# Inverse roots by logarithm and exponential on ScalarE instead of square root and reciprocal

## What was changed

Ahead of the first exponential, ScalarE loads one table set that is named in the program and holds both functions. The root becomes two activations, the logarithm of variance plus epsilon and the exponential of minus one half of it, the second of which waits for the first; it writes the inverse root where the reciprocal wrote it. VectorE's reciprocal goes; the Newton step starts at the exponential's semaphore, after the one-hot of the routing. The order of the rest is kept.

```diff
@@ -223,7 +223,7 @@
             "silu_ready", "transposed", "c_copied", "w_copied", "scales", "products", "mod_ready", "wv_ready",
             "shift_ready", "cleared", "setup_done", "split_hi", "split_lo", "zeroed",
             "b_ps", "w1_copied", "w2_copied", "yT_ready", "yt_ps",
-            "ln_var", "ln_sd", "ln_ready", "z1", "z2", "h_ready", "hT_ps", "hT_ready", "qk_ps", "v_ps",
+            "ln_var", "ln_log", "ln_root", "ln_ready", "z1", "z2", "h_ready", "hT_ps", "hT_ready", "qk_ps", "v_ps",
             "q_ready", "k_ready", "v_ready", "s_ps", "a_ready", "u_ps", "m_ready", "o_ps", "o_read",
             "h2_ready", "h2_copied", "h2T_ps", "h2T_ready", "lg_ps", "t_ready", "rk_ps", "pos_ready",
             "dve", "cum_ready", "cnt_ps", "tab_cols", "tab_ps", "pads_ready", "pads_in", "table_ready",
@@ -434,6 +434,7 @@
             act.dma_start(small[:], c_small).then_inc(S["small_in"], 16)
             act.dma_start(gateS[:], row(gate).broadcast_to((P, 1))).then_inc(S["small_in"], 16)
 
+            act.preload_act_table_set("natural_log_exp_and_others")
             act.wait_ge(S["c_in"], 16)
             act.activation(cS[:, 1, :], cS[:, 0, :], ACT.Exp, scale=-1.0).then_inc(S["exp_c"], 1)
             act.wait_ge(S["small_in"], 32)
@@ -442,7 +443,9 @@
             def norm_roots(n):
                 at = norm_columns(n)
                 act.wait_ge(S["ln_var"], n + 1)
-                act.activation(rs[:, n % 2, 0, at], mv[:, at, 1], ACT.Sqrt, bias=eps).then_inc(S["ln_sd"], 1)
+                act.activation(rs[:, n % 2, 0, at], mv[:, at, 1], ACT.Ln, bias=eps).then_inc(S["ln_log"], 1)
+                act.wait_ge(S["ln_log"], n + 1)
+                act.activation(rs[:, n % 2, 1, at], rs[:, n % 2, 0, at], ACT.Exp, scale=-0.5).then_inc(S["ln_root"], 1)
 
             def normalize(n, half, dst, done):
 
@@ -654,28 +657,23 @@
                 at = norm_columns(n)
                 return [rs[:, n % 2, i, at] for i in range(4)] + [mv[:, at, 0], mv[:, at, 1]]
 
-            def root_inverse(n):
-                sd, r, t, nb, mean, var = root_tiles(n)
-                dve.wait_ge(S["ln_sd"], n + 1)
-                return mark(dve.reciprocal(r, sd))
-
-            def root_square(n, k):
-                sd, r, t, nb, mean, var = root_tiles(n)
-                after(k)
+            def root_square(n):
+                log, r, t, nb, mean, var = root_tiles(n)
+                dve.wait_ge(S["ln_root"], n + 1)
                 return mark(dve.scalar_tensor_tensor(out=t, in0=r, scalar=-0.5, in1=r, op0=ALU.mult, op1=ALU.mult))
 
             def root_error(n, k):
-                sd, r, t, nb, mean, var = root_tiles(n)
+                log, r, t, nb, mean, var = root_tiles(n)
                 after(k)
                 return mark(dve.scalar_tensor_tensor(out=t, in0=var, scalar=EPS, in1=t, op0=ALU.add, op1=ALU.mult))
 
             def root_refined(n, k):
-                sd, r, t, nb, mean, var = root_tiles(n)
+                log, r, t, nb, mean, var = root_tiles(n)
                 after(k)
                 return mark(dve.scalar_tensor_tensor(out=r, in0=t, scalar=1.5, in1=r, op0=ALU.add, op1=ALU.mult))
 
             def root_shift(n, k):
-                sd, r, t, nb, mean, var = root_tiles(n)
+                log, r, t, nb, mean, var = root_tiles(n)
                 after(k)
                 dve.scalar_tensor_tensor(out=nb, in0=mean, scalar=-1.0, in1=r, op0=ALU.mult,
                                          op1=ALU.mult).then_inc(S["ln_ready"], 1)
@@ -773,7 +771,7 @@
                             bank[0][:, 0:NB].rearrange("p (t b) -> p t b", t=1).broadcast_to(
                                 (P, TI, NB))).then_inc(S["c_copied"], 1)
             aggregate(0, first_statistics(0)).then_inc(S["ln_var"], 1)
-            root_shift(0, root_refined(0, root_error(0, root_square(0, root_inverse(0)))))
+            root_shift(0, root_refined(0, root_error(0, root_square(0))))
             dve.wait_ge(S["scales"], 1)
             mark(dve.tensor_copy(mod[:, 0:3:2, :], bank[4][:, 0:3 * D].rearrange("p (s d) -> p s d", s=3)[:, 0:3:2, :]))
             k = mark(dve.tensor_scalar(mod[:, 1, :], bank[4][:, D:2 * D], 1.0, None, ALU.add))
@@ -797,7 +795,7 @@
             mark(dve.tensor_copy(Mst[:, 0, 0, :], bank[3][0:MEM, 0:D]))
             dve.tensor_copy(wqkv[:, 2 * MEM:], bank[2][:, 0:D]).then_inc(S["wv_ready"], 1)
             aggregate(0, first_statistics(1)).then_inc(S["ln_var"], 1)
-            root_shift(1, root_refined(1, root_error(1, root_square(1, root_inverse(1)))))
+            root_shift(1, root_refined(1, root_error(1, root_square(1))))
             dve.wait_ge(S["products"], 2)
             then(dve.tensor_copy(mod[:, 3:6, :], bank[5][:, 0:3 * D].rearrange("p (s d) -> p s d", s=3)))
             dve.wait_ge(S["exp_gate"], 1)
@@ -839,12 +837,10 @@
                     split_low(i)
                 if has(l):
                     kl = best_two(l)
-                if normed(f):
-                    kr = root_inverse(f)
                 if has(l):
                     kl = one_hot(l, kl)
                 if normed(f):
-                    kr = root_square(f, kr)
+                    kr = root_square(f)
                 if has(l):
                     taken(l, kl)
                 if normed(f):
```

## The program it belongs to

```python
def _layernorm(x, axis=-1, eps=1e-05):
    m = jnp.mean(x, axis=axis, keepdims=True)
    v = jnp.var(x, axis=axis, keepdims=True)
    return (x - m) / jnp.sqrt(v + eps)

mod = (_silu(c) @ wmod).reshape(32, 6, 1, -1)      # sa, ca, ga, sb, cb, gb; ga and gb kept away from 0
h = _layernorm(x) * (1 + ca) + sa
x = x + ga * attention(h)      # per step: r = q M^T, then M = 0.99 M + v^T k / 32, M is 32 x 32 and summed over the batch
h = _layernorm(x) * (1 + cb) + sb
x = x + gb * experts(h)        # softmax gate, top 2 of 8, W2 gelu(W1 h + b1) + b2
```

## Baseline

| | |
|---|---|
| median of three | 507.25 us (504.96 to 507.47) |
| profiled execution | 503.35 us, span 501.4 us |
| busy share of the span: TensorE, VectorE, ScalarE, GpSimd | 81%, 83%, 79%, 62% |
| 40 to 160 us of the span (120 us), busy: TensorE, VectorE, ScalarE, GpSimd | 116.31, 113.02, 106.69, 86.59 us |
| chain that ended last, by engine | TensorE 62%, GpSimd 9%, VectorE 9%, ScalarE 8%, issue 7% |
| table loads on ScalarE | four of 1283 ns, ahead of the first exponential, the first square root, the exponential of the weights and the first gelu |

### Profiler output for the unedited kernel

The page is one execution under the profiler, slowest core; times in us unless marked ns, Lnnn a source line. Parts: engine busy times, 40 slices in busy tenths (PEclk is TensorE's granted clock), DMA queues, the critical chain, the costliest instruction groups (busy, mean ns, idle before and its releaser), DMA issues.

```text
span 501.4 us, 11312 instructions
## 1 busy us (share of the span) xinstructions
PE 406.9 (81%) x3127; PEld 364.6 (73%) x3127; DVE 416.8 (83%) x1351; ACT 397.1 (79%) x956; POOL 310.0 (62%) x294
## 2 busy tenths in 40 slices
PE   3699999999999932894999999999999999991000
PEld 1367687777778721794999999999999999981000
DVE  5659999999998856694799999999999999980794
ACT  4268898898889732493899999999999999990851
POOL 0000777877777777887656655565555657885474
PEclk9889999999999965696899999999999999996555
DMA  4964211111111112512432323232233222201999
GB/s 125 313 169 124 65 50 51 50 51 51 49 51 53 53 49 64 132 43 76 141 93 75 87 81 85 78 85 82 82 87 86 74 80 71 73 21 26 400 342 247
DMA packets 56172, 50.33 MB, mean 100 GB/s; under 512 B 8442, under 2 KB 45734, under 8 KB 56113
## 3 DMA queue, kind: packets, MB, share of 16 engines
q1 hardware_dynamic: 46704, 32.22, 22.7%
q0 software_dynamic: 8640, 17.06, 10.3%
q10 hardware_dynamic: 768, 0.36, 0.3%
HBM read 27.16 MB, written 23.37 MB: 101 GB/s over the span
## 4 chain that ended last, share of the span: by engine, by line
PE 62%; POOL 9%; DVE 9%; ACT 8%; issue 7%; DMA 3%; ACTq 0%; POOLq 0%; SPq 0%; DVEq 0%
PE bank L1176 12%; POOL routed L410 7%; PE bank L1180 6%; DVE bank L960 3%; PE bank L1163 3%; PE kv L1163 3%; PE bank L1165 3%; PE bank L1164 3%; PE kv L1165 3%; PE kv L1164 3%; PE bank L1151 3%; PE bank L1189 3%; PE bank L1067 2%; PE bank L1087 2%; PE bank L1078 2%
## 5 line engine op out<-in xcount | busy, mean ns | idle before, releaser
L419 POOL DMA_INDIRECT y_rows<-hn,arena x142 | 148.7, 1047 | 83.8 <-ACT hn L589 59.1
L410 POOL DMA_INDIRECT routed<-rows,pos x128 | 140.0, 1094 | 86.2 <-DVE pos L757 47.5
L929 DVE TENSOR_TENSOR gl<-stage,gh 128x1024 fp32r<-128x1024 f32 x71 | 86.6, 1219 | 4.3 <-ACT gh L576 4.3
L1176 PE MATMUL bank<-gh,W2s 128*128 128x256 f32 x568 | 80.7, 284 | 1.2 <-ACT hn L589 1.2
L576 ACT ACTIVATE gh<-stage 128x1024 fp32r<-128x1024 f32 x71 | 75.4, 1062 | 2.3
L1176 PEld LDWEIGHTS bank<-gh,W2s 128*128 128x128 f32 x568 | 74.1, 191 | 1.4 <-issue 1.4
L571 ACT ACTIVATE stage<-kv,bs 128x256 f32<-128x256 f32 x144 | 56.7, 475 | 8.9 <-PE kv L1165 8.4
L922 DVE CAST W2s<-W2hl 128x1024 fp32r x71 | 49.4, 695 | 13.0 <-PE bank L1180 4.1
L571 ACT ACTIVATE stage<-bank,bs 128x256 f32<-128x256 f32 x140 | 55.1, 475 | 6.3 <-PE bank L1165 5.8
L939 DVE CAST W1s<-W1hl 128x1024 fp32r x71 | 48.6, 685 | 0.9 <-issue 0.9
L1180 PE MATMUL bank<-gl,W2s 128*128 128x256 f32 x284 | 45.8, 283 | 0.0
(11 more groups left out here) (185 smaller groups left out, 1030.2 us busy)
## 6 DMA issues: line engine op xcount, KB each, us to landing
arena<-routed SPq DMA_DIRECT2D x71, 132.0 KB, 2.3
X<-in_L_attn_x SPq DMA_DIRECT2D x64, 64.0 KB, 2.1
rows<-y_rows SPq DMA_DIRECT2D x8, 512.0 KB, 7.5
stage<-y_rows SPq DMA_DIRECT2D x8, 512.0 KB, 6.7
out<-X SPq DMA_DIRECT2D x12, 256.0 KB, 6.3
y_rows<-hn,arena POOLq DMA_INDIRECT x142
W1hl<-in_L_ffn_W SPq DMA_DIRECT2D x2, 1024.0 KB, 6.9
routed<-rows,pos POOLq DMA_INDIRECT x128, 2.3
```

Source lines behind the costliest of these rows:

```text
L410: pool.indirect_dma_start(routed, bass.IndirectOffsetOnAxis(pos[:, n % RB, k * BC + j:k * BC + j + 1], 0), rows[:, n % RB, k, j, :], None) ...
L419: pool.indirect_dma_start(y_rows, bass.IndirectOffsetOnAxis(tin[:, j.place, h, D:D + 1].bitcast(I32), 0), ysb[:, j.place % YSLOTS, h, :], ...
L929: dve.tensor_tensor(gl[:, b, :], g[:, b, :], gh[:, b, :].bitcast(F32), ALU.subtract).then_inc(S["gl_ready"], 1)
L1176: pe.matmul(y, W2s[:, b, f, i * D:(i + 1) * D], gh[:, b, f * TR:(f + 1) * TR], start=(f == 0 and i == 0), stop=False)
```

## Timing with the edit

The kernel now needs 0.74% more time.

| | before | after |
|---|---|---|
| median | 503.96 us (42 runs) | 507.92 us (42 runs) |
| ratio to before | | 1.0074 (95% interval 1.0057 to 1.0091) |
| profiled execution, span | 503.35 us, 501.4 us | 506.20 us, 504.4 us |
| one stage, start to start of the copy of the transposed rows | 99.29 to 108.97: 9.68 us | 101.17 to 111.09: 9.92 us |
| busy time of the 128 scatters | 140.0 us | 143.0 us |

The change costs 0.74% (interval 0.57 to 0.91%), 3.7 us on the median of 503.96 us. The ratio is taken from the fast runs alone, so it is not quite the quotient of the two medians, 1.0079. The three runs of before that the prediction started from were on the high side, at 507.25 us.

What follows compares the result with a forecast made beforehand. GpSimd's scatters were taken to bound the attention part, with 3.1 us of stage growth swallowed; three early stages passing on 0.3 to 0.6 us made 0 to +0.6 us on 507.25 us, forecast 507.4 us, range 505.2 to 509.8 us.

Steps and rivals of the forecast that it cites:

- That GpSimd's scatters hold the first part: Attention stages: GpSimd's scatters of routed rows hold the whole part's chain, 115 of 128 starting with only their own issue ahead.
- That the stages may grow by up to 3.1 us unseen, because ScalarE waits that long for a row buffer: Attention stages: their growth together, if under 3.1 us, does not move the end; ScalarE's wait for a row buffer swallows it.
- That the buffer is the gate: End of the scatters: they release ScalarE's last second normalization, which waits 3.1 us for a row buffer a scatter still reads.
- That the copy of the values comes 0.1 to 0.2 us later in a stage: ScalarE in each stage: copy of the values, and TensorE behind it, 0.1 to 0.2 us later; 1.4 to 2.8 us over some 14 stages.
- That only the three stages before the first scatter count, 0.3 to 0.6 us: Stages before the first scatter: only these three pass their delay on to the end, 0.3 to 0.6 us.
- That the table loads are worth nothing: ScalarE ahead of the first square root: the removed 1283 ns load falls while ScalarE waits for first variances, counted as nothing.
- That the chance was against slower by over 0.5%: Whole kernel: chance 0.15 of slower by over 0.5%, 0.74 of within 0.5%, 0.11 of faster by over 0.5%.
- The rival to slower: Attention stages: the pair exposes 0.45 us in each of 15, 6.8 us, the wait takes 3.1 us; 511 us; no separate chance.

## Afterwards

### Why the prediction missed the cost, and where it was right

- **That GpSimd's scatters hold the first part.** Right, and more so than said: they run one behind the other from 49 us to the end of the last at 228 us. In four altered kernels the change of their busy time, from -10.2 to +3.0 us in one profiled execution each, has the sign and about the size of the change of the measured time, from -9.9 to +3.7 us.
- **That the stages may grow by up to 3.1 us unseen, because ScalarE waits that long for a row buffer.** This is the step that failed. It took the scatters' lengths as fixed. One scatter in seven starts while VectorE multiplies the normalized rows, and it ends only 0.84 us after these multiplications do, whenever they come. So the row of scatters is tied to the stage: 9.68 us grew to 9.92 us, the held scatter from 1.63 to 1.87 us, and the wait at the buffer only went from 3.1 to 2.9 us. Nothing was swallowed. With three VectorE operations a stage left out of the changed kernel (the scales and the shift of the normalized rows) and the stage still at 9.92 us, long rows of scatters took 0.96 us each, ScalarE's wait for the buffer and TensorE's stop of 7 us were gone, and the kernel took 494.0 us; part of that gain is the work left out.
- **That the buffer is the gate.** It is one of two. In the second part, TensorE's ninth tile of 256 rows waits 7 us for results that leave through GpSimd behind the last routed scatter; that resumption moved from 235.33 to 238.93 us. The prediction didn't follow the scatters beyond the first part.
- **That the copy of the values comes 0.1 to 0.2 us later in a stage.** Mis-sized: 0.23 us. The exponential's 0.21 us ran its full length ahead of the copy, while the small copy ahead of the root lets the next instruction start after 0.10 us. Over 14 stages of 0.24 us that is 3.4 us, already more than the 3.1 us of the wait.
- **That only the three stages before the first scatter count, 0.3 to 0.6 us.** Their part was 0.66 us, a little more than forecast (the first scatter's start went from 49.02 to 49.68 us). The 3.0 us that the scatters' busy time grew came on top, together the 3.64 us by which the last scatter starts later.
- **That the table loads are worth nothing.** Right. Two of the four loads of 1283 ns went; the first activation behind the variances started at 7.76 us instead of 7.77. The Trainium skill, on the page "ScalarE: Activation LUTs", section "Table sets: the hidden batching unit", says that one set holds both functions and that taking them one after the other costs one load; the trace agrees, with one load for all 19 pairs.
- **That the chance was against slower by over 0.5%.** The measured 0.74% (interval 0.57 to 0.91%) is slower beyond that bound, by 3.7 us, where 0 to 0.6 us had been summed. That the time of 507.92 us lies in the range of 505.2 to 509.8 us, and near the 507.4 us forecast, is luck: the sum started from three runs at 507.25 us, while 42 runs of before have their median at 503.96 us, and from there it gives 504.0 to 504.6 us. The rival to slower, 0.45 us in each of 15 stages less the 3.1 us of the wait, has the size of the change, 3.7 us, but not its way: the stage grew by 0.24 us, and the wait took nothing off.

The main cause of the 0.74% is therefore the place of the second activation: the exponential stands directly behind the logarithm, ahead of ScalarE's copy of the values, makes each stage 0.24 us longer, and GpSimd's scatters, held once a stage by VectorE, come later with the stages. A useless copy put there in the kernel before, with square root, reciprocal and tables untouched, made the stage 9.90 us, the held scatter 1.86 us and the kernel 0.45% slower (0.13 to 0.78%). The exponential moved behind the copies of the values and keys, with everything else of the change kept, gave a stage of 9.67 us, a held scatter of 1.63 us and a time of 0.9969 of before (0.9927 to 1.0012).

For the hold, the Trainium skill's page "SBUF — State Buffer" has a rule: a VectorE instruction with two inputs in SBUF contends with a GpSimd instruction that reads SBUF (section "Who interferes with whom"), and the second one to issue is blocked until the first finishes (section "Summary: rules for kernel authors"). The trace agrees in that the scatter that came second was held, 1.87 us instead of 0.96, though through two overlapping multiplications and not one. For the other order it shows no such block: a VectorE operation on two inputs in SBUF that started 0.24 us behind a scatter took 0.66 us, no longer than others of its shape (0.66 to 0.69 us). No run here shows which of the scatter's accesses is the one that is held.

### What to carry to other kernels

An engine that always has the next instruction ready isn't a fixed length of work: look whether its instructions have two durations, and what the other engines do while the long ones start; a wait behind such an engine is no slack if the engine is tied to what you make longer. Before a small dependent operation is added to an engine, find the place in its program where the next operation isn't the one that another engine is about to wait for: here the same 0.21 us went with a cost of 0.74% ahead of one copy and, behind it, with none that the runs show (0.9969 of before, 0.9927 to 1.0012). And follow a queue to its last entry, since what stands behind it can be a gate much later.

### What the hardware showed unexpectedly

- A scatter that starts inside a VectorE multiplication, addition or subtraction of 128x512 on two SBUF inputs is held, and two such operations that overlap (78.16 to 78.23 us before) hold it as one; from the end of the last it then needs 0.82 to 0.85 us more. From the second to the 92nd scatter of all five kernels this has three exceptions: one, in the kernel with three VectorE operations left out, ended 0.84 us after the first of two overlapping operations (53.02 us), and the 92nd scatters of before and after, which started 0.03 us behind an operation, weren't held at all, while that operation took 0.75 us. A gap of 0.03 us ends the hold (78.83 to 78.86 us), and so does another kind of operation behind (the aggregation of the statistics, behind the addition that ends at 81.53 us; the scatter from 81.23 us ended at 82.35). A scatter that had begun 0.24 us ahead of such an operation took its usual 0.96 us, and the operation its usual 0.66:

```profile
82.66 0.96 POOL L410 DMA_INDIRECT routed<-rows,pos  x1 [0.30 <-issue]
82.90 0.66 DVE L725 TENSOR_TENSOR W1hl<-W1hl 128x512 fp32r<-128x512 f32 x1
```

- The hold makes two engines that share no semaphore in this place run in step: seven scatters a stage, whether the stage took 9.68 or 9.92 us.
- In the five profiled executions the start of the scatters went with the mean granted clock of TensorE in the stretch from 25 to 40 us: 49.0 and 49.7 us at 0.86 (before and after), 49.1 us at 0.88 (changed kernel with three VectorE operations left out), 51.1 us at 0.71 (exponential behind the copies of values and keys), and 53.1 us at 0.55 (kernel before with the useless copy), where most of the stretch ran at 1.2 GHz. So starts are compared here only between before and after.
